# Graph attention on one core: first slots rearranged, and the score masks dealt out anew among three engines

## What was changed

By the code 147 masks stay with TensorE (unit 1, and the last six slots), 273 are ScalarE's (units 2 and 3, and unit 0 in one slot of four), and 92 are VectorE's (unit 0 in the other slots), written at the end of the slot before. The jobs of the lead-in and of the first slots move; x has two input buffers; the two bias columns are loaded ahead of the adjacency; the bias row of the output is made in slot 5; in the lead-in the quads wait head by head.

```diff
-    FIRST_JOBS = {-8: "q0", -7: "k0", -6: "q1", -5: "k1", -4: "v0", -3: "v1"}
+    FIRST_JOBS = {-8: ("q0", 0), -7: ("k0", 0), -6: ("q1", 0), -5: ("k1", 0), -4: ("v0", 0), -3: ("v1", 0), -2: (None, 0),
+                  -1: ("q0", 1), 0: ("k0", 1), 1: ("v0", 1), 2: ("q1", 1), 3: ("k1", 1)}
+    BIAS_SLOT = 5
-    MATRIX_MASKS = (1, 3)
+    AHEAD_MASKS = (0,)
+    MATRIX_MASKS = (1,)
...
-        x_in = sb("x_in", [P, TT, D])
+        x_in = [sb(f"x_in{i}", [P, TT, D]) for i in range(2)]
...
+        def by_vector(q):
+            return not by_matrix(q) and q % G in AHEAD_MASKS and group_summed(q // G - 1) is None
+
+        def seeds(q):
+            return sum(not by_matrix(i) and by_vector(i) == by_vector(q) for i in range(q + 1))
...
         def stats_slots(b):
-            return tile_slots(b, (-8, -8, -8, -8), (-2, -2, -1, -1), (2, 2, 3, 4))
+            if b < 4:
+                return [None, [-8] * TT, [-1, -1, 0, 0], [1, 1, 2, 2]][b]
+            return [SLOTS * (b - 4) + i for i in (6, 7, 7, 8)]
         def norm_slots(b):
-            return tile_slots(b, (-7, -7, -6, -6), (0, 1, 1, 1), (6, 6, 7, 8))
+            if b < 3:
+                return [None, [-6, -6, -5, -5], [1, 1, 2, 2]][b]
+            return [SLOTS * (b - 3) + i for i in (6, 6, 7, 8)]
...
             load_weight("k", Wk)
-            sp.dma_start(adj_raw[:, :, :], ...)
             for w, src in (("q", bq), ("k", bk)):
                 sp.dma_start(b_col[w][:, :], ...)
+            sp.dma_start(adj_raw[:, :, :], ...)
...
             def load_x(b):
-                wait(sp, normed_ready, b * TT)
-                sp.dma_start(x_in[:, :, :], x_tiles[b]).then_inc(x_loaded, 16)
+                wait(sp, normed_ready, (b - 1) * TT)
+                sp.dma_start(x_in[b % 2][:, :, :], x_tiles[b]).then_inc(x_loaded[b % 2], 16)
...
             def quad(s):
-                wait(pe, max_taken, (n * TT + t) * G)
+                if s >= 0:
+                    wait(pe, max_taken, (n * TT + t) * G)
...
                 for j in range(G):
+                    if s < 0:
+                        wait(pe, max_taken, (n * TT + t - 1) * G + j + 1)
...
+            def seed_ahead(s):                      # VectorE
+                q = s * G
+                if not 0 <= q < GROUPS * TT * G or not by_vector(q):
+                    return
+                wait(dve, probs_ready, bank_user(q) + 1)
+                dve.tensor_scalar(bank_of(q)[:, :], maskT[:, q // G % TT, :].bitcast(fp32), MASK_SCALE, None,
+                                  ALU.mult).then_inc(seeded_ahead, 1)
...
                 low_h(s)
                 layer_norm(s)
+                seed_ahead(s + 1)
...
                 high_part(s)                        # ScalarE's slot
                 take_v(s)
-                seed(s, 0)
                 exponential(s - 1, 3)
...
                 exponential(s, 0)
                 seed(s, 2)
+                seed(s, 3)
                 exponential(s, 1)
                 take_maxima(s)
                 high_h(s)
                 exponential(s, 2)
+                seed(s + 1, 0)
```

More of the change, by code:

```diff
@@ L74, in gnn_attention @@
         c_row = sb("c_row", [P, D])
-        x_in = sb("x_in", [P, TT, D])
-        stats = sb("stats", [P, TT, 6])
-        mean_var = sb("mean_var", [P, TT, 2])
+        x_in = [sb(f"x_in{i}", [P, TT, D]) for i in range(2)]
+        stats = [sb(f"stats{i}", [P, TT, 6]) for i in range(2)]
+        mean_var = [sb(f"mean_var{i}", [P, TT, 2]) for i in range(2)]
         var_eps = sb("var_eps", [P, TT])
@@ L137, in gnn_attention @@
         c_ready = sem("c_ready")
-        x_loaded = sem("x_loaded")
+        x_loaded = [sem(f"x_loaded{i}") for i in range(2)]
         x_first = [sem(f"x_first{t}") for t in range(TT)]
@@ L159, in gnn_attention @@
         seeded = sem("seeded")
+        seeded_ahead = sem("seeded_ahead")
         scores_done = sem("scores_done")
@@ L185, in job_at @@
             if s in FIRST_JOBS:
-                return FIRST_JOBS[s], 0
+                return FIRST_JOBS[s]
             b, f = divmod(s, SLOTS)
@@ L189, in job_at @@
             b += JOB_OF[f]
-            if s < -2 or not has(b) or (j[0] == "o" and b == B - 1):
+            if s < 0 or not has(b) or (j[0] == "o" and b == B - 1):
                 return None, 0
@@ L221, in by_matrix @@
             return q % G in MATRIX_MASKS or q < 2 or q // G >= SLOTS * B - MAX_AHEAD
-        def seeds(q):
-            return sum(not by_matrix(i) for i in range(q + 1))
         def group_summed(s):
@@ L235, in halves_h @@
                 return [(0, d) for d in range(DT)]
+            if s in (-4, -3):
+                return [(1, s + 4)]
             b, d = s // SLOTS + 2, s % SLOTS - H_AT
-            return [(b, d)] if 0 <= d < DT and has(b) and b > 0 else []
+            return [(b, d)] if 0 <= d < DT and has(b) and b > 1 else []
         def h_bank(b, d):
             return ps_max[1 + d] if b == 0 else ps_max[1]
-        def tile_slots(b, first, second, at):
-            return first if b == 1 else second if b == 2 else [SLOTS * (b - 3) + i for i in at]
         def stats_slots(b):
-            return tile_slots(b, (-8, -8, -8, -8), (-2, -2, -1, -1), (2, 2, 3, 4))
+            if b < 4:
+                return [None, [-8] * TT, [-1, -1, 0, 0], [1, 1, 2, 2]][b]
+            return [SLOTS * (b - 4) + i for i in (6, 7, 7, 8)]
         def norm_slots(b):
-            return tile_slots(b, (-7, -7, -6, -6), (0, 1, 1, 1), (6, 6, 7, 8))
+            if b < 3:
+                return [None, [-6, -6, -5, -5], [1, 1, 2, 2]][b]
+            return [SLOTS * (b - 3) + i for i in (6, 6, 7, 8)]
         def tiles_at(s, slots):
@@ L280, in _ @@
             for t in range(TT):
-                sp.dma_start(x_in[:, t, :], x_tiles[0][:, t, :]).then_inc(x_first[t], 16)
+                sp.dma_start(x_in[0][:, t, :], x_tiles[0][:, t, :]).then_inc(x_first[t], 16)
             def load_weight(w, src):
@@ L287, in _ @@
             load_weight("k", Wk)
-            sp.dma_start(adj_raw[:, :, :], adj.rearrange("(t p) k -> p t k", p=P)).then_inc(loaded["adj"], 16)
             for w, src in (("q", bq), ("k", bk)):
@@ L291, in _ @@
                              allow_slow_non_contiguous=True).then_inc(loaded["bqk"], 16)
+            sp.dma_start(adj_raw[:, :, :], adj.rearrange("(t p) k -> p t k", p=P)).then_inc(loaded["adj"], 16)
             load_weight("v", Wv)
@@ L333, in _ @@
             load_x(1)
+            load_x(2)
             stack_up(0)
-            load_x(2)
+            load_x(3)
             stack_maxima(0)
@@ L338, in _ @@
                 stack_up(2 * b + 1)
-                if has(b + 3):
-                    load_x(b + 3)
+                if has(b + 4):
+                    load_x(b + 4)
                 stack_maxima(2 * b + 1)
@@ L361, in inverse_deviation @@
                 wait(pool, mean_var_ready, (b + 1) * TT)
-                pool.tensor_scalar(var_eps[:, :], mean_var[:, :, 1], EPS, None, ALU.add).then_inc(rs_step, 1)
+                pool.tensor_scalar(var_eps[:, :], mean_var[b % 2][:, :, 1], EPS, None, ALU.add).then_inc(rs_step, 1)
                 wait(pool, rs_step, done + 1)
@@ L375, in inverse_deviation @@
                 wait(pool, rs_step, done + 6)
-                pool.tensor_tensor(mean_rstd[:, :], mean_var[:, :, 0], rstd[:, :], ALU.mult).then_inc(rs_step, 1)
+                pool.tensor_tensor(mean_rstd[:, :], mean_var[b % 2][:, :, 0], rstd[:, :], ALU.mult).then_inc(rs_step, 1)
                 wait(pool, rs_step, done + 7)
@@ L476, in attend @@
                 if n == 0 and k == 0:
-                    pe.wait_ge(job_taken["k0"], 2)
+                    pe.wait_ge(job_taken["q0"], 2)
                 for j in range(G):
@@ L527, in unit @@
                         pe.wait_ge(minus_ready, DT)
-                        pe.wait_ge(c_ready, 1)
                     pe.matmul(dst[:, :], mask_diag[:, :], maskT[:, k, :], start=True, stop=False)
                 else:
-                    wait(pe, seeded, seeds(q))
+                    wait(pe, seeded_ahead if by_vector(q) else seeded, seeds(q))
                 pe.matmul(dst[:, :], stacks[g][:KROWS, 1, j, k * P:(k + 1) * P], stacks[g][:KROWS, 0, j, :],
@@ L569, in job @@
                         wait(pe, job_taken[before], its + 1)
+                    if s == BIAS_SLOT + 1:
+                        pe.wait_ge(c_ready, 1)
                 hi, lo = hT_hi[b % 2], hT_lo[b % 2]
@@ L603, in value_bias @@
             def value_bias():
-                pe.wait_ge(maskT_ready, TT - 1)
+                pe.wait_ge(job_taken["v1"], 2)
                 pe.wait_ge(bv_wide_ready, 1)
@@ L608, in value_bias @@
                 for g in range(DT):
-                    mm = pe.matmul(ps_prob[0][:, :D], bv_wide[:, g, :], w_raw["o"][:, g, :], start=(g == 0),
+                    mm = pe.matmul(ps_job[:, :D], bv_wide[:, g, :], w_raw["o"][:, g, :], start=(g == 0),
                                    stop=(g == DT - 1))
@@ L635, in _ @@
```

(29 more changed lines are left out.)

## The computation

```python
# x (16, 512, 256), adj (512, 512) of 0 and 1, 8 heads of 32
h = jnp.maximum(_layernorm(x, axis=-1), 0.0)
q, k, v = (h @ W + b).reshape(b, n, 8, 32)          # for Wq, Wk, Wv
scores = jnp.einsum('bqhd,bkhd->bhqk', q, k) / jnp.sqrt(32.)
scores = scores + (1.0 - adj)[None, None, :, :] * -1000000000.0
attn = jax.nn.softmax(scores, axis=-1)
out = jnp.einsum('bhqk,bkhd->bqhd', attn, v).reshape(b, n, 256)
return x + out @ Wo + bo
```

## Baseline

| | before |
|---|---|
| measured, median of 3 | 698.7 us |
| the profiled execution: its time / span in the trace | 698.32 us / 696.5 us |
| busy: TensorE, VectorE, ScalarE, GpSimd | 665.6, 526.6, 520.7, 553.0 us |
| the same from 340 to 580 us | 238.85, 193.83, 194.49, 207.77 us |
| chain that ended last, shares | TensorE 78%, VectorE 6%, ScalarE 6%, issue 3% |
| masks by the code: TensorE, ScalarE | 269, 243 of 512 |
| granted TensorE clock, mean | 0.985 |

### Profiler output for the unedited kernel

The page is one execution under the profiler, slowest core; times in us unless marked ns, Lnnn a source line. Parts: engine busy times, 40 slices in busy tenths (PEclk is TensorE's granted clock), DMA queues, the critical chain, the costliest instruction groups (busy, mean ns, idle before and its releaser), DMA issues.

```text
span 696.5 us, 13139 instructions
## 1 busy us (share of the span) xinstructions
PE 665.6 (96%) x3833; PEld 381.7 (55%) x3833; DVE 526.6 (76%) x1449; ACT 520.7 (75%) x988; POOL 553.0 (79%) x531
## 2 busy tenths in 40 slices
PE   6678999999999999999999999999999999999798
PEld 6354556555555655555565556555555555555254
DVE  4687778687978879797887878787787877777612
ACT  4329787878788787878878788887878888687652
POOL 4107888889888887988888898988888898687882
PEclk9889999999999999999999999999999999999999
DMA  6433354543525464352546445253644524354502
GB/s 188 93 93 90 78 138 107 155 120 88 138 68 153 105 168 108 95 137 60 152 106 168 108 118 129 65 149 93 166 108 131 135 77 103 79 136 107 138 17 75
DMA packets 61061, 79.11 MB, mean 114 GB/s; under 512 B 9152, under 2 KB 35904, under 8 KB 60992
## 3 DMA queue, kind: packets, MB, share of 16 engines
q1 hardware_dynamic: 60992, 78.29, 43.2%
HBM read 19.01 MB, written 8.39 MB: 39 GB/s over the span
## 4 chain that ended last, share of the span: by engine, by line
PE 78%; DVE 6%; ACT 6%; issue 3%; SPq 2%; DMA 2%; POOL 1%; ACTq 0%; POOLq 0%
PE ps_attn L481 17%; PE ps_prob L533 14%; PE ps_job L581 8%; PE ps_max L457 7%; PE ps_job L598 7%; PE ps_prob L529 7%; PE ps_job L591 6%; PE ps_max L533 4%; PE ps_max L494 4%; DVE masked_out L672 3%; ACT probsT L828 2%; PE ps_max L553 2%; SPq L312 2%; ACT ps_max L841 2%; DMA bk_col<-in_L_gnn_bk_dram 1%
## 5 line engine op out<-in xcount | busy, mean ns | idle before, releaser
L672 DVE CUSTOM_DVE_ANT_0 masked_out<-ps_max,mask 128x512 f32<-128x512 f32 x512 | 325.2, 683 | 26.9 <-PE ps_max L457 25.7
L408 POOL TENSOR_TENSOR sums<-sums,probsT 128x512 f32<-128x512 f32 x248 | 310.1, 1291 | 0.7 <-ACT probsT L828 0.7
L828 ACT ACTIVATE probsT<-ps_prob 128x512 f32<-128x512 f32 x384 | 227.6, 594 | 103.8 <-PE ps_prob L533 101.5
L408 POOL TENSOR_TENSOR sums<-probsT 128x512 f32<-128x512 f32 x128 | 160.7, 1286 | 48.2 <-ACT probsT L828 47.4
L533 PE MATMUL ps_prob<-stacks 98*128 98x512 f32 x384 | 164.8, 429 | 1.9 <-ACT ps_prob L841 1.8
L481 PE MATMUL ps_attn<-probsT,v_sb 128*32 128x512 f32 x1024 | 137.1, 607 | 0.5 <-ACT probsT L828 0.5
L533 PEld LDWEIGHTS ps_prob<-stacks 98*128 98x128 f32 x384 | 72.3, 188 | 110.7 <-issue 63.9
L529 PE MATMUL ps_prob<-maskT,mask_diag 128*128 128x512 f32 x263 | 116.6, 443 | 0.0
L828 ACT ACTIVATE probsT<-ps_max 128x512 f32<-128x512 f32 x128 | 76.6, 598 | 11.3 <-PE ps_max L533 4.4
L457 PE MATMUL ps_max<-parts 32*128 32x512 f32 x512 | 65.8, 501 | 10.7 <-ACT parts L854 5.1
L841 ACT ACTIVATE ps_max<-maskT 128x512 f32<-128x512 f32 x122 | 72.8, 597 | 0.4 <-DVE row_max L672 0.4
(11 more groups left out here) (104 smaller groups left out, 916.3 us busy)
## 6 DMA issues: line engine op xcount, KB each, us to landing
stacks<-parts SPq DMA_DIRECT2D x384, 128.0 KB, 2.4
y<-in_x_dram SPq DMA_DIRECT2D x16, 512.0 KB, 3.9
out_dram<-y SPq DMA_DIRECT2D x32, 256.0 KB, 2.5
x_in<-in_x_dram SPq DMA_DIRECT2D x15, 512.0 KB, 3.8
adj_raw<-in_adj_dram SPq DMA_DIRECT2D x1, 1024.0 KB, 7.7
stacks<-max_rows SPq DMA_DIRECT2D x64, 8.0 KB, 2.2
x_in<-in_x_dram SPq DMA_DIRECT2D x4, 128.0 KB, 2.3
wq_raw<-in_L_gnn_Wq_dram SPq DMA_DIRECT2D x1, 256.0 KB, 4.2
```

Source lines behind the costliest of these rows:

```text
L408: pool.tensor_tensor(sums[g][:, j, :], first, probsT[k][:, j, :], ALU.add).then_inc(added, 1)
L672: dve.tensor_tensor_reduce(masked_out[i % 2][:, :], ps_max[j][:, :], mask[:, t, :], 1.0, -3e38, ALU.add, ALU.max, row_max[n % DT][:, j, t: ...
L828: act.activation(probsT[k][:, j, :], bank_of(q)[:, :], ACT.Exp).then_inc(probs_ready, 1)
```

## On the chip

The edit cost 4.5% of the run time.

The changed kernel took 730.82 us (median of 4 runs, 729.52 to 731.67) against 698.25 us before: the ratio is 1.0452, with a 95% interval of 1.0424 to 1.0479. It is 4.5% slower, 32.6 us.

The account below looks back on a forecast made before the run. The prediction took TensorE to set the pace in the body, closely followed by the other engines. From 698.7 us it took 18 us for the masks and 8 us at the start: 672.7, say 673 us, range 659 to 688.

Parts of the forecast that it names:

- ScalarE rises by 0.15 us to 4.20 us per slot, which fits: Kernel body: 30 more masks raise ScalarE's busy time from 4.05 to 4.20 us per slot, judged to fit.
- TensorE gives up 0.23 us per slot, 28 us: Kernel body: 122 masks leave TensorE, each saving one matmul start of 0.23 us, 28 us in all.
- the caution about pipelined matmuls: TensorE's matmuls overlap, so each mask was priced at 0.23 us, not its 0.44 us mean duration, which gives 54 us.
- VectorE's mask costs about 0.6 us and leaves it little idle time, so two thirds of the gain remain: Kernel body: VectorE reaches 4.49 us per slot, its idle time falls from 0.96 to 0.28 us, leaving 18 of 28 us.
- The way to a slower end: VectorE's 0.96 us of waits per slot all stay: 5.6 us in 92 slots, about 746 us; chance of slower 0.07.
- 8 us at the start: Lead-in: earlier biases, a second input buffer and the later norm shorten two waits of the chain, saving 8 us.

## Review

### Why the prediction was wrong

The prediction was 673 us, 659 to 688, faster; the kernel took 730.8 us, 32.6 us more than before.

**The main cause.** ScalarE got a copy of 0.52 us (the mask of unit 3, in every slot) at a place where TensorE's next matmuls wait for what comes behind it. TensorE makes the matmuls of the next maxima (the quad) only when ScalarE has taken the exponential of unit 2, whose bank they share, and in some slots when ScalarE and VectorE have split a part of h or of the maxima. ScalarE does these behind the exponential of unit 0, and begins that when TensorE has gone through quad, attention and unit 0. With the copy in this loop a turn of it took 5.45 us in the changed kernel's chain, in slot 4. Before, the same slot took 4.93 us, and the loop and TensorE's own work ended together there: there was no room for 0.52 us more. In the changed kernel TensorE stood still ahead of the quad in each of a batch's eight slots (medians of 0.12 to 0.79 us). The test of it: with unit 3's masks on TensorE, as before, and everything else as changed, the kernel took 701.05 us; with a copy of the same size added on ScalarE at that place, which nobody reads and no other engine waits for, 729.97 us. That useless copy alone brings back 28.9 us, to within 1 us of the changed kernel. Behind the exponential of unit 2 the same copy cost 14.2 us. So half of the cost goes when the copy leaves this loop. The other half stands in the slots that begin with the next hand-over in ScalarE's list, the high part of q or k, which VectorE and then TensorE wait for: they account for 13.8 us, and the other slots did not lengthen.

**ScalarE rises by 0.15 us to 4.20 us per slot, which fits.** This is the step that failed. The sum gave ScalarE's new copies no price because its busy time left room, and let TensorE's own work set the slot. Busy time was the wrong test: ScalarE was busy 194.5 of 240 us before and 183.0 after (about 4.0 us per slot), and one copy in every slot still cost 28.9 us. The net of 30 more masks hid an exchange: three in four copies for unit 0, which stood at the slot's edge, for a copy in every slot for unit 3, between the exponentials of units 0 and 2. An order of instructions in one engine, and what waits behind each, was in the diff; the sum did not use it.

**TensorE gives up 0.23 us per slot, 28 us.** One start of 0.23 us is what a mask costs where TensorE's list is waited for: with VectorE's 92 masks given to TensorE, the slots concerned rose by 0.23 to 0.24 us each and the kernel to 752.6 us, because unit 0 lies on the loop. Unit 3's mask does not lie there: with the useless copy in place, taking the 122 masks of unit 3 off TensorE changed 729.97 us to 730.82 us, no gain that can be told. The freed time turned into waiting: TensorE was marked busy 238.9 of 240 us before and 218.9 after.

On the time saved, the caution about pipelined matmuls held: their mean duration of 0.44 us would have promised 54 us. The Trainium skill (Trainium Kernel Development and Optimization, "Best Practices") says that TensorE's distance from its limit is not to be judged by matmul busy time. This trace agrees: matmuls of 0.40 us began 0.23 us apart.

**VectorE's mask costs about 0.6 us and leaves it little idle time, so two thirds of the gain remain.** The price was nearly right: 0.68 us long, 0.59 us from start to start in the changed kernel's timeline (401.78 to 402.37 us). The worry was misplaced. With these writes kept and unit 3 back on TensorE, VectorE was busy 211.0 of 240 us and the slot took 5.07 us, against 5.03 before. The whole exchange of unit 0's masks between ScalarE and VectorE made the kernel 701.05 - 695.66 = 5.4 us slower (medians).

**The way to a slower end** was named with the wrong engine: VectorE's waits staying as they were, 746 us. The time was on that side, and VectorE's slot (203.6 us busy in 46 slots, 4.43 us, and 0.8 us of waits) even fits it. But with unit 3 back on TensorE VectorE turned faster under the same writes; its waits in the changed kernel were for ScalarE (13.8 us for the maxima's high part and 11.5 for h's, in 240 us; 8.8 and 6.1 before).

**8 us at the start.** The forecast was that earlier biases and a second input buffer shorten two waits, for the biases and for the second batch's norm through GpSimd's power. Half of it came. The wait for the biases went, and the first quad of the lead-in began at 19.88 us in place of 24.58. The second batch's norm did not come earlier: the chain of the kernel after waits for its input instead, and GpSimd's power began at 19.60 us, before at 19.00.

```profile
8.13 7.94 DMA x_in<-in_x_dram
...
19.60 1.34 POOL rs_guess L379
```

Slot 0 began at 43.91 us in place of 49.35, 5.4 us earlier. With the old masks the whole rearrangement made the kernel 0.4% faster (695.66 us, ratio 0.9934 to 0.9992). In the changed kernel the gain is lost by slot 8, which begins 1.3 us later than before; with the old masks slot 8 begins 3.1 us earlier.

The Trainium skill (Perfetto Trace Analysis, "Optimizing Scalar/DVE Operations") says that ScalarE or VectorE may cause bubbles on other engines without being saturated. This case agrees: TensorE stood 20.5 us ahead of its quads in 240 us, with ScalarE busy 76% of the time. What the page proposes for it, smaller instructions, no run here tried.

What stays open is what a better place for unit 3's copy would bring. With that copy behind the exponential of unit 1 and the hand-overs the kernel still took 727.58 us, since unit 3 then waits for it. No run took unit 3's masks off TensorE without putting a copy in ScalarE's list.

### What to carry to other kernels

When work is moved between engines that are each 80% busy, price it on the loop that it joins, not on the busy time: write down what the engine's list puts behind the new instruction, who waits for that, and whether the loop with it is longer than the slot. An exchange of two equal pieces on one engine wasn't neutral here, as they stood at different places. To test such a suspicion, add a useless instruction of the same size at the place, and in another kernel elsewhere in the same list. The difference is the place. Then look which slots the second one lengthens: here only those with another hand-over behind it, so that even the rest was not load alone.

### What was not expected of the hardware

A copy of 512 columns by ScalarE lasts 0.60 us in the records, and its neighbours start 0.52 us later (404.03, 404.55, 405.07 us): so records overlap on ScalarE as well. The 0.52 us is what the loop paid (4.93 to 5.45 us). The same write by VectorE from SBUF to a PSUM bank lasts 0.68 us, 0.59 from start to start, no faster than ScalarE's.
